# A two-layer transformer kernel on 8 cores: another order of work for layer 0's first slabs

### What is the reference?

```python
xn = _layernorm(x)                                  # x: 2048 tokens x 1024 features
# layer 0: one head, softmax over the head axis (of size 1), so attention is v summed over tokens
x = x + attn0(xn) + ffn0(xn)
# ffn0: its own LayerNorm again, then two dequantised products
h  = (xn - mean(xn)) * rsqrt(var(xn) + 1e-5) * gamma + beta
w1 = (fc1_q - 128) * fc1_scales                     # 1024 x 4096, a scale per 128 rows
y  = silu(h @ w1 + fc1_bias)
w2 = (fc2_q - 128) * fc2_scales                     # 4096 x 1024
ffn0 = xn + 0.5 * (y @ w2 + fc2_bias)
# layer 1: LayerNorm, causal attention with 16 heads, a ReLU feed-forward with quantised values
```

### What was edited?

In part j = 0 alone: TensorE's first tile waits for each weight half before the matmul that needs it, instead of for eight halves at once; four scale matmuls move behind that tile, and halves 6 and 7 use other banks. VectorE computes the variance after one subtraction instead of three (`ln0_norm`), and spreads slab 0's last sums between dequantisations. Slab 3's statistics move from the first half of slab 2 to the second half of slab 1, its subtractions and products into the gaps of slab 1's evictions, and ScalarE does all of slab 3's LayerNorm ahead of slab 2's Silu evictions. Slab 1's LayerNorm results run in one block with one Silu eviction ahead instead of in turn with four. A one-column activation (`table`) of Exp or Silu is put where another table will be needed.

```diff
--- before.py
+++ after.py
@@ -395,7 +395,7 @@
 
 
 def half_bank(n):
-    return ([0, 1, 2, 3, 6, 7, 0, 1] + [6, 7, 4, 5] * 2 + [4, 5, 6, 7] * 4)[n]
+    return ([0, 1, 2, 3, 6, 7, 2, 3] + [6, 7, 4, 5] * 2 + [4, 5, 6, 7] * 4)[n]
 
 
 def tt(c, i):
@@ -630,7 +630,7 @@
         if n == 0:
             e.wait_ge(c.sSS, 5)
             e.wait_ge(c.sSL, 1)
-        before = {6: 1, 7: 2, 8: 5, 9: 6, 12: 9, 13: 10, 14: 11, 15: 12, 16: 15, 17: 16}
+        before = {6: 3, 7: 4, 8: 5, 9: 6, 12: 9, 13: 10, 14: 11, 15: 12, 16: 15, 17: 16}
         if n >= 20:
             e.wait_ge(c.sDH, n - 3)
         elif n in before:
@@ -667,17 +667,22 @@
         for fo in range(NCH):
             i = at_run("a", j, s) + fo
             free_bank(i)
-            if j == 0 and s == 0 and fo in (0, 4):
-                e.wait_ge(c.sDH, 8 + 2 * fo)
+            if j == 0 and s == 0 and fo == 4:
+                e.wait_ge(c.sDH, 16)
             for g in range(NCH):
                 if j == 0 and fo == 0:
                     e.wait_ge(c.sHA, 8 * s + g + 1)
+                    if s == 0:
+                        e.wait_ge(c.sDH, g + 1)
                 mm = e.matmul(bank(c, i % 4), c.W1B[:, 1024 * g + 128 * fo:1024 * g + 128 * (fo + 1)],
                               hs(c, s, g, 1), start=(g == 0), stop=(g == NCH - 1))
             mm.then_inc(c.sMT, 1)
             if j in (1, 2) and fo % 4 == 3:
                 a0_unit(8 * (j - 1) + 2 * s + fo // 4)
             if j == 0 and s == 0:
+                if fo == 0:
+                    for n in range(8, 12):
+                        scale(n)
                 if fo in (1, 2):
                     scale(10 + 2 * fo)
                     scale(11 + 2 * fo)
@@ -686,8 +691,6 @@
             if j == 0 and s == 1:
                 scale(16 + 2 * fo)
                 scale(17 + 2 * fo)
-            if j == 0 and s == 2 and fo == 0:
-                stats(3)
 
     def second_half(j, s):
         e.wait_ge(c.sEA, 32 * j + 8 * s + 8)
@@ -704,6 +707,8 @@
             mm.then_inc(c.sMT, 1)
             if j == 0 and s == 0 and d == 4:
                 stats(2)
+            if j == 0 and s == 1 and d == 1:
+                stats(3)
             if j == 3 and s >= 1 and d == 2:
                 stats(4 + s - 1)
 
@@ -711,8 +716,8 @@
     for n in range(6):
         scale(n)
     stats(0)
-    for n in range(6, 12):
-        scale(n)
+    scale(6)
+    scale(7)
     for j in range(NJ):
         for kind, s in runs(j):
             if kind == "a":
@@ -904,6 +909,10 @@
         if i >= 2:
             e.wait_ge(c.sUD, 4 * (i - 1))
         e.activation(out=a, in_=bank(c, ln_banks(i)[0]), func=AF.Square).then_inc(c.sLA, 1)
+        if i == 1:
+            table(AF.Exp)
+        if i == 2:
+            cast_x(3)
         e.wait_ge(c.sD1, i + 1)
         e.activation(out=rr, in_=a, func=AF.Ln, scale=1.0 + EPS, bias=con(c, c.KE2)).then_inc(c.sLA, 1)
         e.wait_ge(c.sLA, la(i, 2))
@@ -929,6 +938,10 @@
         e.activation(out=a, in_=a, func=AF.Ln, bias=con(c, c.KEPS)).then_inc(c.sLA, 1)
         e.wait_ge(c.sLA, la(i, 2))
         e.activation(out=rs, in_=a, func=AF.Exp, scale=-0.5).then_inc(c.sLA, 1)
+
+    def table(func):
+
+        e.activation(out=c.NBX[:, 0:1], in_=con(c, c.GAM), func=func)
 
     def ln_h(i, g):
         e.wait_ge(c.sUD, 4 * i + g // 2 + 1)
@@ -954,32 +967,26 @@
         ev(0, 0, fo)
     ln_a(1)
     ln_rs(1)
-    for k in range(4):
-        ln_h(1, 2 * k)
-        ln_h(1, 2 * k + 1)
-        ev(0, 0, 4 + k)
+    table(AF.Silu)
+    ev(0, 0, 4)
+    for g in range(NCH):
+        ln_h(1, g)
+    for fo in range(5, 8):
+        ev(0, 0, fo)
     for fo in range(NCH):
         ev(0, 1, fo)
     cast_x(2)
     ln_sq(2)
     ln_sq(3)
-    ln_a(2)
-    ln_rs(2)
-    for g in range(NCH):
-        ln_h(2, g)
-    cast_x(3)
-    for fo in range(3):
-        ev(0, 2, fo)
-    ln_a(3)
-    ln_rs(3)
-    for fo in range(3, 5):
-        ev(0, 2, fo)
-    for g in range(NCH):
-        ln_h(3, g)
-        if g in (1, 4, 6):
-            ev(0, 2, 5 + (1, 4, 6).index(g))
-    for fo in range(NCH):
-        ev(0, 3, fo)
+    for i in (2, 3):
+        ln_a(i)
+        ln_rs(i)
+        for g in range(NCH):
+            ln_h(i, g)
+    table(AF.Silu)
+    for s in (2, 3):
+        for fo in range(NCH):
+            ev(0, s, fo)
     for j in range(1, NJ):
         for s in range(NS):
             for fo in range(NCH):
@@ -1152,50 +1159,46 @@
     def ln0_add(i, k):
         o = 1024 * k
         e.wait_ge(c.sXN, 8 * i + 2 * k + 2)
-        if i == 1:
-            e.wait_ge(c.sED, [10, 12, 14, 15][k])
         e.tensor_tensor(out=xs(c, i, 2 * k, 2), in0=xs(c, i, 2 * k, 2), in1=tt(c, i)[:, o:o + 1024],
                         op=ALU.add).then_inc(c.sPX, 1)
 
-    def ln0_subs(i):
-        for k in range(3):
-            ln0_sub(i, k)
+    def ln0_norm(i):
+        ln0_sub(i, 0)
         d1(i)
+        ln0_sub(i, 1)
+        ln0_sub(i, 2)
+        ln0_d(i, 0)
+        ln0_d(i, 1)
         ln0_sub(i, 3)
-
-    def ln0_ds(i):
-        for k in range(4):
-            ln0_d(i, k)
-
-    def ln0_rest(i, lo=0):
-        for g in range(lo, NCH):
+        ln0_d(i, 2)
+        ln0_d(i, 3)
+
+    def ln0_rest(i):
+        for g in range(NCH):
             ln0_xn(i, g)
         for k in range(4):
             ln0_add(i, k)
 
     split()
     xb(0)
-    for n in range(4):
+    for n in range(5):
         dh(n)
-    ln0_subs(0)
-    dh(4)
-    dh(5)
-    ln0_d(0, 0)
-    ln0_d(0, 1)
-    dh(6)
-    dh(7)
-    ln0_d(0, 2)
-    ln0_d(0, 3)
+    ln0_norm(0)
+    for n in range(5, 8):
+        dh(n)
     xb(1)
     for n in range(8, 16):
         dh(n)
     for g in range(4):
         ln0_xn(0, g)
-    ln0_subs(1)
-    ln0_ds(1)
+    ln0_norm(1)
+    for g in range(4, 8):
+        ln0_xn(0, g)
+    ln0_add(0, 0)
     for n in range(16, 32):
         dh(n)
-    ln0_rest(0, 4)
+        if n in (19, 23, 27):
+            ln0_add(0, n // 4 - 3)
     e.wait_ge(c.sCON, 32)
     e.tensor_copy(out=c.BQ[:, :], in_=con(c, c.B2L, 8))
 
@@ -1211,7 +1214,9 @@
         e.wait_ge(c.sMT, i + 1)
         if j >= 1:
             e.wait_ge(c.sED, 32 * (j - 1) + 8 * s + d + 1)
-        elif d == (7 if s == 1 else 0):
+        elif s == 1 and d in (0, 4):
+            e.wait_ge(c.sPX, 6 + d // 2)
+        elif d == 0:
             e.wait_ge(c.sPX, 4 * (s + 1))
         x = xs(c, s, d, 1)
         e.scalar_tensor_tensor(out=x, in0=bank(c, i % 4), scalar=0.5, in1=x,
@@ -1233,26 +1238,42 @@
 
     def between(s, d):
         n = 8 * s + d
-        if n == 2:
-            for g in range(4):
-                ln0_xn(1, g)
+        if n < 4:
+            ln0_xn(1, 2 * n)
+            ln0_xn(1, 2 * n + 1)
         if n == 4:
-            ln0_subs(2)
+            ln0_add(1, 0)
+            ln0_add(1, 1)
+            ln0_sub(2, 0)
+            d1(2)
+            ln0_sub(2, 1)
+        if n == 5:
+            ln0_sub(2, 2)
+            ln0_d(2, 0)
+        if n == 6:
+            ln0_d(2, 1)
+            ln0_sub(2, 3)
         if n == 7:
-            ln0_d(2, 0)
-            ln0_d(2, 1)
+            ln0_d(2, 2)
+            ln0_d(2, 3)
         if n == 8:
-            ln0_d(2, 2)
+            ln0_add(1, 2)
         if n == 9:
-            ln0_d(2, 3)
-        if n == 10:
-            for g in range(4, 8):
-                ln0_xn(1, g)
-        if 11 <= n < 15:
-            ln0_add(1, n - 11)
+            ln0_add(1, 3)
+        if n == 11:
+            ln0_sub(3, 0)
+            d1(3)
+            ln0_sub(3, 1)
+        if n == 12:
+            ln0_sub(3, 2)
+            ln0_d(3, 0)
+        if n == 13:
+            ln0_d(3, 1)
+            ln0_sub(3, 3)
+        if n == 14:
+            ln0_d(3, 2)
         if n == 15:
-            ln0_subs(3)
-            ln0_ds(3)
+            ln0_d(3, 3)
             ln0_rest(2)
             ln0_rest(3)
             sum_xn()
```

### Where does the old version spend its time?

How to read it: one execution, slowest core, us unless ns; L and a number is a source line. 1 busy time by engine, 2 the same in 40 slices (tenths; PEclk the granted TensorE clock), 3 DMA queues, 4 the chain that set the end, 5 groups by cost and what they waited for, 6 DMA issues and landing times.

```text
span 1457.6 us, 19493 instructions; the slowest of 8 cores (1440.0 to 1457.6 us)
## 1 busy us (share of the span) xinstructions
PE 1388.1 (95%) x6752; PEld 588.4 (40%) x6752; DVE 638.3 (44%) x977; ACT 582.0 (40%) x637; POOL 152.8 (10%) x241
## 2 busy tenths in 40 slices
PE   4898979999999999999899999999999999799998
PEld 1343434444444444444343444344434344243343
DVE  7586730640643596333566225442153311243214
ACT  4666123023013333333256454545444444344441
POOL 0000000000000003550022001220012200022000
PEclk8899989999999999999999999999999999899999
DMA  9410795745732536760377127871188711687314
GB/s 266 143 58 1 217 278 151 235 125 150 224 123 59 153 95 185 261 224 8 73 105 112 46 87 156 146 103 45 58 168 145 102 49 59 159 158 104 72 44 101
DMA packets 64477, 183.89 MB, mean 126 GB/s; under 512 B 7408, under 2 KB 7536, under 8 KB 60800
## 3 DMA queue, kind: packets, MB, share of 16 engines
q0 software_dynamic: 29792, 73.41, 28.2%
q1 hardware_dynamic: 34592, 109.24, 23.4%
HBM read 214.08 MB, written 20.97 MB: 161 GB/s over the span
## 4 chain that ended last, share of the span: by engine, by line
PE 87%; DMA 4%; DVE 3%; ACT 2%; issue 2%; SPq 1%; DVEq 0%; ACTq 0%; POOLq 0%
PE PS L815 16%; PE PS L801 15%; PE PS L675 14%; PE PS L702 13%; PE PS L852 9%; PE PS L770 8%; PE PS L833 5%; PE PS L764 4%; DMA XO<-x1sp 2%; PE PS L622 1%; DMA SC<-fc1s 1%; PE PS L625 1%; DMA X<-x 1%; PE PS L744 1%; ACT H L935 1%
## 5 line engine op out<-in xcount | busy, mean ns | idle before, releaser
L1058 ACT ACTIVATE PT<-PS,NBP 128x2048 bf16<-128x2048 f32 x96 | 188.6, 1965 | 213.5 <-PE PS L833 206.9
L675 PE MATMUL PS<-H,W1B 128*128 128x512 bf16 x1024 | 238.2, 390 | 23.9 <-ACT Y L941 9.3
L815 PE MATMUL PS<-H,WR 128*128 128x512 bf16 x1024 | 236.7, 379 | 4.6 <-DVE Y L1377 3.7
L801 PE MATMUL PS<-Y,BR 128*128 128x512 fp8e4 x1024 | 233.4, 379 | 3.0 <-DVE Y L1377 3.0
L702 PE MATMUL PS<-Y,W2B 128*128 128x512 bf16 x1024 | 223.3, 380 | 2.7 <-DVE X L1217 2.7
L941 ACT ACTIVATE Y<-PS,CO 128x512 bf16<-128x512 f32 x128 | 87.5, 687 | 277.0 <-PE PS L675 277.0
L675 PEld LDWEIGHTS PS<-H,W1B 128*128 128x128 bf16 x1024 | 100.6, 99 | 153.3 <-issue 42.8
L592 POOL DMA_DIRECT2D WR<-wa x160 | 84.5, 528 | 705.5 <-PE PS L815 650.9
L1064 ACT ACTIVATE PT<-PS,NBP 128x1024 bf16<-128x1024 f32 (+3 forms) x128 | 94.6, 790 | 146.5 <-PE PS L833 146.5
L702 PEld LDWEIGHTS PS<-Y,W2B 128*128 128x128 bf16 x1024 | 100.0, 98 | 123.4 <-issue 3.4
L815 PEld LDWEIGHTS PS<-H,WR 128*128 128x128 bf16 x1024 | 98.8, 98 | 121.9 <-issue 9.3
(11 more groups left out here) (109 smaller groups left out, 1014.5 us busy)
## 6 DMA issues: line engine op xcount, KB each, us to landing
WR<-wa POOLq DMA_DIRECT2D x160, 256.0 KB, 5.0
ZI<-w2l POOLq DMA_DIRECT2D x16, 1024.0 KB, 7.5
BR<-w SPq DMA_DIRECT2D x32, 512.0 KB, 3.2
x1sp<-X SPq DMA_DIRECT2D x4, 2048.0 KB, 6.5
XO<-x1sp SPq DMA_DIRECT2D x32, 256.0 KB, 6.4
out<-XO SPq DMA_DIRECT2D x32, 256.0 KB, 5.7
TI<-fc1q SPq DMA_DIRECT2D x12, 512.0 KB, 8.6
TT<-fc1s SPq DMA_DIRECT2D x12, 512.0 KB, 12.1
```

The lines of the kernel that those rows point to most:

```text
L675: mm = e.matmul(bank(c, i % 4), c.W1B[:, 1024 * g + 128 * fo:1024 * g + 128 * (fo + 1)], hs(c, s, g, 1), start=(g == 0), stop=(g == NCH - 1))
L801: mm = e.matmul(pb, c.BR[:, 4096 * (b % 2) + 128 * g:4096 * (b % 2) + 128 * (g + 1)], c.Y1[:, W * g:W * (g + 1)], start=(g == 0), stop=(g ...
L815: mm = e.matmul(pb, c.WR[:, 1024 * (a % 4) + 128 * g:1024 * (a % 4) + 128 * (g + 1)], rhs, start=(g == 0), stop=(g == NCH - 1))
L1058: e.activation(out=c.PT[:, 2048 * (t % 2):2048 * (t % 2 + 1)], in_=c.PS[:, 0:2048], func=AF.Exp, scale=0.125, bias=c.NBP[:, p:p + 1]).then ...
```

### How long did it take before?

| | |
|---|---|
| time, median of 3 runs | 1456.72 us (1456.57 to 1457.02) |
| the profiled execution: time, span of its slowest core (3) | 1459.18 us, 1457.6 us |
| spans of the cores | 1440.0 to 1457.6 us |
| PE, DVE, ACT busy, share of the span | 95%, 44%, 40% |

### What happened to the run time?

New time over old: 0.9891, so faster.

The changed kernel takes 0.9891 of the time before, 95% interval 0.9872 to 0.9911: about 1440.9 us against 1456.72 us (three runs, of 1440.05, 1441.09 and 1441.53 us). In some runs, of either kernel, one or both dies show a lower granted clock and the time is longer (here 1603 and 1663 us); every time and ratio of this document is of the other runs. The profiled execution took 1440.05 us; its slowest core is again core 3, with a span of 1438.5 us against 1457.6. The mean of the eight spans in the profiled executions went from 1448.7 to 1433.0 us.

What follows compares the result with a forecast made beforehand. It took TensorE as held up by stalls in the first 200 us, so savings ahead of 193 us reach the end. Terms 0.5 + 7.5 + 1.5 + 7 = 16.5 us, less 2 us, gave 1442 us, range 1434 to 1450.

Steps and rivals of the forecast that it cites:

- The start: First tile of part 0: products no longer wait for eight weight halves, but four scale matmuls follow them; 0.5 us gained.
- Slab 1: Slab 1's first tile 4 us earlier, VectorE's late-sum wait of 2.67 us gone, about 1 us of low clock: 7.5 us.
- Slabs 2 and 3: Slab 3's LayerNorm under second-half products: 4.91 us wait goes, 3 to 5 us of new waits; together 1 to 2 us.
- The wait for part 1's weights: Ahead of part 1: loads start some 20 us earlier, 8.84 us wait shrinks to about 2; 7 to 8 us, slowest core.
- Less 2 us for another core as the slowest: Whole kernel: 2 us taken off the summed gain because another core becomes the slowest.
- The way to a slower kernel that was named: VectorE parks slab 0's and 1's evictions; slab 2's first wait 15 us or more; about 1461 us; slower: 0.04.

### Why was the prediction right?

The main cause of the measured outcome is that TensorE stalls less in the first 190 us and runs less of them at the low clock (on the mean of the cores it was granted 0.96 instead of 0.87 from 40 to 80 us, and 1.00 instead of 0.91 from 80 to 100 us). Part 1, the second quarter of the hidden units, begins at 172.75 instead of 188.60 us on the mean of the cores, 15.85 us earlier, and the time fell by 15.8 us (1456.7 to 1440.9 us). The waits of TensorE ahead of part 1, summed in the timelines, went from 38.3 to 27.7 us; that is 10.6 us of the 15.85. The matmuls are the same in number, so the other 5.3 us is, by subtraction, the same work run faster. With the change to the first tile, slab 0's sums and slab 1's LayerNorm alone, part 1 begins 9.1 us earlier (1447.8 us in all); with slab 3's LayerNorm moved ahead alone, 6.35 us earlier (0.9956 of the time before).

The prediction of 1442 us (1434 to 1450) held, and its route too: the time was made where it said, by the waits that it named. That it came within about 1 us is partly luck. By the stage starts its terms of 0.5, 7.5, 1.5 and 7 us measured 0.5, 8.7, 4.1 and 4.3 us on the mean of the cores, so two that were too small made up for one that was too large (the 7 us was meant for core 3, where it measured 8.4 us). Term by term:

- The start, predicted 0.5 us for waits per piece in the first tile. The first tile starts 3.8 us earlier on the mean (29.26 to 25.49 us), but its matmuls then keep the pace of ScalarE's results, the granted clock of core 3 from 20 to 40 us is 0.66 instead of 0.74, and slab 1's statistics start 0.5 us earlier. That start differs by up to 0.8 us between executions, and the first tile was not put back alone, so the size fits and is not shown.
- Slab 1, predicted 7.5 us for an earlier variance, a table loaded ahead and no wait for slab 0's sums. Counting the 3.46 us of slab 3's statistics that moved ahead of it, slab 2's first half begins 9.2 us earlier, 8.7 us without the start. Taken back singly, the early table load is worth 1.8 us, the early variance 3.5 us and the spread sums 4.0 us. The delays themselves are of the predicted size (1.28 us and 2.26 us on ScalarE, 2.67 us on TensorE); the low clock behind them, put at 1 us, was undersized.
- Slabs 2 and 3, predicted 1 to 2 us as the difference of a wait of 4.91 us that goes and 3 to 5 us of new ones (by these figures it would be -0.1 to 1.9 us). The new waits came to 0.55 + 0.87 + 0.98 + 2.95 = 5.35 us on core 3, a little over what was said. The stretch still became shorter, by 2.8 us on core 3 (37.4 to 34.6 us) and 4.1 us on the mean: with slab 3's LayerNorm in the old place there were three more waits behind the 4.91 us one (0.24, 0.33 and 0.90 us) and the granted clock was 0.75 from 130 to 140 us, and neither was counted. This term was the furthest off in proportion.
- The wait for part 1's weights, predicted 7 us on the slowest core. On core 3 it was 8.84 - 2.18 = 6.66 us, and 8.82 - 7.07 = 1.75 us behind it. On the mean it is 2.55 and 1.74 us, since before four of the eight cores waited under 3 us. The cause given, that the loads start too late, is half shown: with the loads delayed again, to 4.9 us ahead of slab 2's second half (15.1 to 16.7 us with the change, 5.6 or 7.2 us before), the mean wait grew by 1.25 of those 2.55 us. The other half stays open. With only slab 3's LayerNorm moved ahead it fell to 2.18 us on every core.
- Less 2 us for another core as the slowest. In the two profiled executions core 3 stayed the slowest and gained 19.1 us, more than the others because it had been the worst before; the mean span fell by 15.7 us. In other runs of both kernels another core is the slowest. By the end of part 1's first 32 matmuls the cores were 17.6 us ahead (15.85 and 1.74), so 1.9 us was given back later. That is within the scatter of the mean span between runs (1432.3 to 1435.4 us for the changed kernel), and with the change to slabs 0 and 1 alone the span fell by 11.1 us, more than the 9.1 us by which part 1 came earlier; so it is not shown to be a cost of the change. In these two executions most of it is seen in one wait of layer 1, for the loads of its streamed weights: 4.7 us instead of 3.0 us on the mean of the cores. Core 1 shows it best, before and then after (the view of waits: who waited for what, us, times, longest):

```profile
PE PS L815 <- DMA WR<-wa: 1.9, 3, 1.4
```

```profile
PE PS L820 <- DMA WR<-wa: 7.4, 8, 2.4
```

Why these loads come later against the products was not tried.

The way to a slower kernel that was named, VectorE holding slab 2's first evictions for 15 us, did not come about. VectorE is busy for all of 100 to 120 us and holds TensorE there, but for 0.55 to 0.98 us at a time.

### What carries over to other kernels?

Price a delay on the way to TensorE by its length and by the low clock that follows: here 1.28 us of a table load and 2.26 us of a late variance, both on ScalarE, cost 1.8 and 3.5 us at the start of part 1, and 2.67 us of waiting for a late eviction, on TensorE itself, 4.0 us. In a chain that crosses engines, hand over the small result (here the variance, after one of four subtractions) before the bulk, and load the next table in a wait that is there anyway. When cores differ and the metric is the slowest, read a stage on all of them: on core 3 the wait for weights looked like 8.4 us of gain, and it was 4.3 us on the mean.

### What did the runs show of the hardware?

The low clock does not follow from the length of a wait alone. Ahead of part 1 core 1 waited 2.18 us in both kernels; before and then after, its timeline of TensorE has

```profile
185.82 8.72 PE L675 MATMUL PS<-H,W1B 128*128 128x512 bf16 x32 [2.18 <-DVE W1B L1091]
```

```profile
172.12 7.07 PE L677 MATMUL PS<-H,W1B 128*128 128x512 bf16 x32 [2.18 <-DVE W1B L1098]
```

The granted clock was 0.83 from 180 to 190 us in the first and 1.00 from 170 to 180 us in the second. Both had 27.79 us of unbroken matmuls ahead of the wait. With only slab 3's LayerNorm moved ahead, seven cores of eight ran these 32 matmuls in 7.07 us after the same wait of 2.18 us; with slab 1's variance late, five did. What decides it is not shown.

A switch of ScalarE's table cost its load of 1.28 us and no more: in the changed kernel the next activation starts 0.02 us after the load, and taking the load off the chain moved the Ln by 1.28 us. So it is between two activations without a wait; ScalarE, core 3, kernel before:

```profile
52.34 1.52 ACT L935 ACTIVATE H<-YF,CO 128x512 bf16<-128x512 f32 x2 [0.16 <-DVE YF L1142]
53.88 1.28 ACT L941 ACT_TABLE_LOAD   x1
55.17 0.69 ACT L941 ACTIVATE Y<-PS,CO 128x512 bf16<-128x512 f32 x1
```

The results end at 53.86, the load runs from 53.88 to 55.16, and the Silu starts at 55.17 us. The Trainium skill, "ScalarE: Activation LUTs", section "What ACT_TABLE_LOAD costs", gives about 1283 ns for the load, which the trace agrees with, and adds a drain of about 1380 ns for a switch, 2.66 us together; no trace here shows that part, and the measurement decides. The Trainium skill, "ScalarE: Activation LUTs", section "Table sets: the hidden batching unit", lists a set that holds both exp and ln; the traces agree, also with Exp as the first of the two (one load, at 43.67 us, ahead of the Exp and the Ln at 45.74 us in the changed kernel).
